# Column sums of a similarity matrix moved from TensorE to ScalarE and GpSimd in a fused attention and FFN layer

**Profile.** One profiled execution on the slowest core, in us unless ns is written; L12 is line 12 of the kernel. 1 busy time (PEld: TensorE's weight loads), 2 busy tenths in 40 slices (PEclk: granted clock), 3 DMA queues, 4 the chain that ended last, 5 costly groups with the idle time before them and its releaser, 6 DMA issues.

```text
span 681.5 us, 10333 instructions; the slowest of 8 cores (678.3 to 681.5 us)
## 1 busy us (share of the span) xinstructions
PE 660.3 (97%) x3384; PEld 307.9 (45%) x3384; DVE 296.5 (44%) x662; ACT 330.6 (49%) x443; POOL 113.1 (17%) x117
## 2 busy tenths in 40 slices
PE   2979999999999999999999999999999999999998
PEld 1535543444444444444445444344444444444443
DVE  5846335633564285347423443440352226136131
ACT  4644313883587188448810000288347708825750
POOL 1221440002400520240042000000240051024001
PEclk9979999999999999999999999999999999999999
DMA  7989897322441455146242000000240051024003
GB/s 248 295 109 132 118 237 133 116 71 93 169 171 64 155 186 154 50 168 204 76 154 93 1 1 0 1 2 1 63 184 1 0 186 63 1 92 155 1 1 123
DMA packets 25266, 69.40 MB, mean 102 GB/s; under 512 B 2688, under 2 KB 7808, under 8 KB 25216
## 3 DMA queue, kind: packets, MB, share of 16 engines
q1 hardware_dynamic: 12384, 43.02, 20.1%
q0 software_dynamic: 12688, 25.69, 16.0%
q10 hardware_dynamic: 144, 0.03, 0.0%
HBM read 61.40 MB, written 16.78 MB: 115 GB/s over the span
## 4 chain that ended last, share of the span: by engine, by line
PE 95%; DVE 2%; DMA 1%; issue 1%; ACT 1%; DVEq 0%; POOL 0%; ACTq 0%; POOLq 0%
PE s L315 17%; PE s L389 16%; PE q L356 16%; PE s L403 16%; PE s L348 16%; PE s L335 4%; PE s L396 4%; PE tb L259 2%; PE q L281 1%; DMA stage<-x 1%; DVE bnout L489 1%; DVE bnout L490 1%; PE q L340 1%; PE q L272 0%; PE q L288 0%
## 5 line engine op out<-in xcount | busy, mean ns | idle before, releaser
L815 ACT ACTIVATE hb<-s,fb1c 128x512 bf16<-128x512 f32 x256 | 172.1, 688 | 95.8 <-PE s L348 95.7
L356 PE MATMUL q<-hb,u2sb 128*128 128x512 bf16 x512 | 148.5, 380 | 0.0
L348 PE MATMUL s<-pT,v1sb 128*128 128x512 bf16 x512 | 148.4, 379 | 0.0
L315 PE MATMUL s<-xT 128*128 128x512 bf16 (+3 forms) x640 | 127.3, 355 | 0.8 <-ACT xT L709 0.8
L389 PE MATMUL s<-w2sb,xT 128*128 128x512 bf16 x512 | 117.1, 379 | 0.0
L403 PE MATMUL s<-w2sb,cf 128*128 128x512 bf16 x512 | 117.0, 379 | 0.0
L610 DVE TENSOR_TENSOR stage<-s,stage 128x512 f32<-128x512 f32 x64 | 42.0, 687 | 123.9 <-PE s L403 123.9
L901 POOL DMA_DIRECT2D out<-stage x31 | 17.8, 573 | 442.4 <-DVE stage L610 437.1
L315 PEld LDWEIGHTS s<-xT 128*128 128x128 bf16 x640 | 59.1, 100 | 61.9 <-issue 10.1
L893 POOL TENSOR_TENSOR stage<-stage,b2b 128x1024 f32<-128x1024 f32 x32 | 76.1, 2378 | 58.4 <-DMA stage<-x 58.0
L553 DVE SCALAR_TENSOR_TENSOR cf<-s,bc 128x512 bf16<-128x512 f32 (+2 forms) x80 | 47.9, 610 | 71.0 <-PE s L315 63.3
(11 more groups left out here) (73 smaller groups left out, 405.9 us busy)
## 6 DMA issues: line engine op xcount, KB each, us to landing
stage<-x SPq DMA_DIRECT2D x80, 512.0 KB, 4.5
out<-stage POOLq DMA_DIRECT2D x31, 512.0 KB, 3.4
w2sb<-W POOLq DMA_DIRECT2D x8, 512.0 KB, 24.2
v1sb<-V POOLq DMA_DIRECT2D x4, 512.0 KB, 11.8
u2sb<-U POOLq DMA_DIRECT2D x4, 512.0 KB, 11.7
b2b<-b SPq DMA_DIRECT2D x1, 512.0 KB, 14.0
u1sb<-U POOLq DMA_DIRECT2D x1, 512.0 KB, 8.4
v2sb<-V POOLq DMA_DIRECT2D x1, 512.0 KB, 37.7
```

What stands on the lines that cost most here:

```text
L315: ins = e.matmul(sbank[bank][:, 0:w], own[:, dc * 512 + s_ * 128:dc * 512 + (s_ + 1) * 128], other[:, dc * 512:dc * 512 + w], start=(dc == ...
L348: ins = e.matmul(sbank[bank][:, :], v1sb[:, rc * 4096 + fc * 128:rc * 4096 + (fc + 1) * 128], pT[t][:, rc * 512:(rc + 1) * 512], start=(rc ...
L356: ins = e.matmul(qbank[rc][:, :], u2sb[:, fc * 256 + rc * 128:fc * 256 + (rc + 1) * 128], hbf[fc % 4][:, :], start=(fc == 0), stop=(fc == 31))
L815: e.activation(out=hbf[fc % 4][:, :], in_=sbank[bank][:, :], func=AFT.Gelu_apprx_tanh, bias=fb1c[:, fc:fc + 1]).then_inc(s_free[bank], 1)
```

**Starting point.**

| | before |
|---|---|
| time, median of 3 | 683.3 us (682.95 to 683.49) |
| profiled execution, its own time | 683.07 us |
| its span (slowest core; cores 678.3 to 681.5) | 681.5 us |
| TensorE busy | 660.3 us (97%) |
| VectorE busy | 296.5 us (44%) |
| ScalarE busy | 330.6 us (49%) |
| GpSimd busy | 113.1 us (17%) |
| granted TensorE clock, core by core | 0.994 to 0.997 |

**Task.**

```python
xn = layernorm(x)                                   # x (16, 2048, 1024) f32
# part A, called with xn
sq = sum(xn * xn, -1, keepdims=True)
normed = xn * rsqrt(maximum(sq, 1e-12))
sim = einsum('bnd,bmd->bnm', normed, normed)        # 2048 x 2048 per sequence, symmetric
counter = sum(relu(sim), -1, keepdims=True)
counter = softplus(counter @ W1 + b1)               # W1 (1, 1024)
A = concatenate([xn, counter], -1) @ W2             # W2 (2048, 1024)
# part F, called with xn
P = xn @ U1                                         # U1 (1024, 256)
H = gelu(P @ V1 + fb1)                              # V1 (256, 4096)
F = (H @ U2) @ V2 + b2                              # U2 (4096, 256), V2 (256, 1024)
return x + A + F
```

**Patch.** The column sums leave TensorE. ScalarE multiplies each chunk by r of its rows into one of four fp32 buffers (`below`), and GpSimd adds it to an fp32 accumulator of 128 x 2048 in the room of `cf` (`add_below`). The chunks that VectorE leaves lie in twelve buffers (`hb` and `pT`) in place of eight. At the end VectorE adds the row sums on a diagonal to the accumulator, splits the whole into two bf16 halves, and TensorE's products with ones (bf16, two per group of 512) both sum over the 128 partitions and spread; they stand at steps 8, 9, 12 and 13 of the first FFN group. ScalarE makes the first batch's bias itself, tile by tile for the first twelve tiles, and r comes in six groups in place of five. In the first batch VectorE takes the statistics of the second batch's first four tiles before it copies the counters out, and the order of statistics and rows is new.

```diff
-SCALES = ((0, 1), (1, 2), (2, 3), (3, 4), (4, 5), (5, 6), (6, 8), (8, 10), (10, 12), (12, 14), (14, 16))
-FACTORS = ((0, 4), (4, 6), (6, 8), (8, 12), (12, 16))
+SCALES = tuple((i, i + 1) for i in range(12)) + ((12, 14), (14, 16))
+ROW_AT = (3, 5, 7, 9, 10, 12)
+SPREAD_AT = (8, 9, 12, 13)
+SIM_BUFS = 12
+FACTORS = ((0, 4), (4, 6), (6, 8), (8, 10), (10, 12), (12, 16))
...
+    scaled = [sb(f"scaled{i}", [128, 512]) for i in range(4)]
...
-    relu = [cf[:, i * 512:(i + 1) * 512] for i in range(8)]
+    acc = cf[:, :].bitcast(F32)
...
+    simbuf = hbf + [p[:, h * 512:(h + 1) * 512] for p in pT for h in range(2)]
+    halves = [[v[:, :].bitcast(BF16)[:, s * 512:(s + 1) * 512] for s in range(2)] for v in scaled]
...
# TensorE
-                    if len(pend) == 6:
-                        for _ in range(4):
-                            column_sum(b, *pend.pop(0), False)
-                    if k < g or s_ > 0:
-                        pend.append((i, k))
-                if s_ == 2 and g > 0:
-                    row_sums(b, g - 1)
...
-        def spread(b, g, dst, done):
-            e.matmul(dst[:, :], onesf[32 * g:32 * g + 2, :], crows[32 * g:32 * g + 2, :],
-                     start=True, stop=True).then_inc(done, 1)
+        def spread(b, k):
+            bank = k % 2
+            e.wait_ge(tb_free[bank], spread_use(b, k) - 1)
+            e.wait_ge(sum_split, 4 * b + k + 1)
+            for part in range(2):
+                ins = e.matmul(tbank[bank][:, :], onesb[:, :], halves[k][part], start=(part == 0), stop=(part == 1))
+            ins.then_inc(tb_full[bank], 1)
...
# VectorE
+                if before:
+                    e.wait_ge(scale_done, before)
+                e.scalar_tensor_tensor(out=simbuf[n % SIM_BUFS][:, 0:w], in0=sbank[bank][:, 0:w], scalar=0.0,
...
+        def whole_sums(b):
+            def part(k):
+                return bc[:, k * 512:(k + 1) * 512]
+
+            own = identbf[:, :].unsqueeze(1).to_broadcast([128, 4, 128])
+            for k in range(4):
+                ins = e.tensor_tensor(out=part(k).rearrange("p (j f) -> p j f", j=4), in0=own,
+                                      in1=csum[:, 4 * k:4 * k + 4].unsqueeze(2).to_broadcast([128, 4, 128]),
+                                      op=MUL)
+            settle(ins)
+            for k in range(4):
+                e.wait_ge(acc_done, CH[b, 15, 3][1] + 1)
+                ins = e.tensor_tensor(out=part(k), in0=part(k), in1=acc[:, k * 512:(k + 1) * 512], op=ADD)
+            settle(ins)
+            for k in range(4):
+                ins = e.tensor_copy(halves[k][0], part(k))
+            settle(ins)
+            for k in range(4):
+                e.tensor_tensor(out=halves[k][1], in0=part(k), in1=halves[k][0], op=SUB).then_inc(sum_split, 1)
+
+        def counters(b, k):
+            e.wait_ge(tb_full[k % 2], spread_use(b, k))
+            e.tensor_copy(bc[:, k * 512:(k + 1) * 512], tbank[k % 2][:, :]).then_inc(tb_free[k % 2], 1)
...
+            whole_sums(b)
+            if b == 0:
+                for i in range(4):
+                    stats(1, i, i % 2, loads_before(i, False))
+                column_math(0)
+            for k in range(4):
+                counters(b, k)
...
# ScalarE
             e.activation(out=nr[0][:, j0:j1], in_=i2[:, j0:j1], func=AFT.Sqrt).then_inc(inv_done, 1)
+            e.wait_ge(inv_done, n + 1)
+            e.activation(out=y2[:, j0:j1], in_=nr[0][:, j0:j1], func=AFT.Copy, scale=-1.0).then_inc(inv_minus, 1)
+            e.wait_ge(inv_minus, n + 1)
+            for i in range(j0, j1):
+                ins = e.activation(out=biasn[0][:, i:i + 1], in_=m2[:, i:i + 1, 0], func=AFT.Copy,
+                                   scale=y2[:, i:i + 1])
+            ins.then_inc(stat_done[0], 1)
...
+        def below(b, i):
+            if b == 0:
+                e.wait_ge(r_done, next(m for m, (_, j1) in enumerate(FACTORS) if i < j1) + 1)
+            for k in range(i // 4 + 1):
+                w = below_width(i, k)
+                if w:
+                    chunk, n, _ = CH[b, i, k]
+                    if n >= 4:
+                        e.wait_ge(acc_done, n - 3)
+                    e.wait_ge(s_free[R["sim", b, i, k][0]], sims_freed[b, i, k])
+                    e.activation(out=scaled[n % 4][:, 0:w], in_=simbuf[chunk % SIM_BUFS][:, 0:w], func=AFT.Copy,
+                                 scale=nr[b][:, 16 + i:17 + i]).then_inc(scale_done, 1)
+
         def projected(b, t):
+            e.wait_ge(scale_done, CH[b, 15, 3][1] + 1)
...
# GpSimd
+        def add_below(b, i):
+            if i == 1:
+                e.wait_ge(acc_zero, b + 1)
+            for k in range(i // 4 + 1):
+                w = below_width(i, k)
+                if w:
+                    n = CH[b, i, k][1]
+                    e.wait_ge(scale_done, n + 1)
+                    part = acc[:, k * 512:k * 512 + w]
+                    if (b, i, k) in acc_before:
+                        e.wait_ge(acc_done, acc_before[b, i, k])
+                    e.tensor_tensor(out=part, in0=part, in1=scaled[n % 4][:, 0:w], op=ADD).then_inc(acc_done, 1)
...
+        e.memset(acc, 0.0).then_inc(acc_zero, 1)
         r_parts(0)
...
         r_parts(1)
-        bias(6)
         r_parts(2)
+        add_below(0, 1)
+        r_parts(3)
+        add_below(0, 2)
         load_u1()
...
+            if n == 15:
+                for i in range(1, 16):
+                    add_below(1, i)
+                e.wait_ge(sum_split, 8)
```

More of the change, by code:

```diff
@@ L23 @@
 ZCAP = 30.0
-SCALES = ((0, 1), (1, 2), (2, 3), (3, 4), (4, 5), (5, 6), (6, 8), (8, 10), (10, 12), (12, 14), (14, 16))
-FACTORS = ((0, 4), (4, 6), (6, 8), (8, 12), (12, 16))
+SCALES = tuple((i, i + 1) for i in range(12)) + ((12, 14), (14, 16))
[3 more added lines that the diff above has]
+FACTORS = ((0, 4), (4, 6), (6, 8), (8, 10), (10, 12), (12, 16))
+NF = len(FACTORS)
 VAR_MIN = 1e-5 * 1e-12 / D / (1.0 - 1e-12 / D)
@@ L49, in ring_table, with below_width @@
     return at
+def below_width(i, k):
+    return 512 if k < i // 4 else (i % 4) * 128
 def chunk_numbers():
-    at, n = {}, 0
+    at, n, m, upto = {}, 0, 0, []
     for b in range(NB):
@@ L56, in chunk_numbers @@
             for k in range(i // 4 + 1):
-                at[b, i, k] = n
-                n += 1
+                has = below_width(i, k) > 0
+                at[b, i, k] = (n, m if has else None, upto[n - SIM_BUFS] if n >= SIM_BUFS else 0)
+                n, m = n + 1, m + has
+                upto.append(m)
     return at
@@ L101, in build_program @@
     identbf = sb("identbf", [128, 128], BF16)
-    onesf = sb("onesf", [128, 128])
+    onesb = sb("onesb", [128, 128], BF16)
     w1c = sb("w1c", [128, 8])
@@ L158, in build_program @@
     s_free = [sem(f"s_free{i}") for i in range(4)]
[L159 to L163, removed]
+    acc_zero = sem("acc_zero")
+    scale_done = sem("scale_done")
+    acc_done = sem("acc_done")
+    row_done = sem("row_done")
+    sum_split = sem("sum_split")
     z_ready = sem("z_ready")
@@ L173, in build_program @@
     p_split = sem("p_split")
-    mean_minus = sem("mean_minus")
+    inv_minus = sem("inv_minus")
     last_stored = sem("last_stored")
@@ L183, in tb_use, with spread_use @@
     def tb_use(b, i):
-        return 9 * b + i // 2 + 1
+        return 10 * b + i // 2 + 1
+    def spread_use(b, k):
+        return 10 * b + 8 + k // 2 + 1
     def freed_before(e, key):
-        _, _, prev = R[key]
+        bank, _, prev = R[key]
         if prev is not None:
             what, value = prev
-            e.wait_ge(out_done if what == "out" else s_free[R[key][0]], value)
+            e.wait_ge(out_done if what == "out" else s_free[bank], value)
     def bank_full(e, key):
@@ L202, in build_program, with loads_before @@
     b2bc, _ = bass.broadcast_tensor_aps(b2[0:1, :], b2b[:, :])
+    def loads_before(i, again):
+        g, j = i // 4, i % 4
+        return 16 * (2 + 4 * g + (2 if again else 0) + j // 2 + 1)
     def res_slot(n):
@@ L229, in sync_program @@
                 if g == 0 and j < 2:
-                    e.wait_ge(xn_full[0], 16)
+                    e.wait_ge(xn_full[0], 13 + j)
                 elif j < 2:
@@ L265, in r_rows @@
             e.wait_ge(r_split[b], m + 1)
-            if 5 * b + m > 0:
-                e.wait_ge(rb_copied, 5 * b + m)
+            if NF * b + m > 0:
+                e.wait_ge(rb_copied, NF * b + m)
             if b == 1:
@@ L275, in r_rows @@
             ins.then_inc(rb_full, 1)
[L277 to L291, removed]
         def sims(b):
-            pend = []
             if b == 0:
@@ L299, in sims @@
                 if b == 0:
-                    if i in (3, 5, 7, 9, 13):
-                        r_rows(0, (3, 5, 7, 9, 13).index(i))
+                    if i in ROW_AT:
+                        r_rows(0, ROW_AT.index(i))
                     if i < 15:
@@ L304, in sims @@
                 e.wait_ge(tb_free[i % 2], tb_use(b, i))
-                if b == 1 and i == 0:
```

(214 more changed lines are left out.)

5 lines of the change are left out of this document (1 added, 4 removed).

**Outcome.** About level: a run takes 0.41% less time than it did.

| | before | after |
|---|---|---|
| time, median of 7 runs | 683.3 us (682.95 to 683.98) | 680.4 us (679.7 to 681.9) |
| ratio | | 0.9959, 95% interval 0.9947 to 0.997 |
| profiled execution, its own time | 683.07 us | 679.74 us |
| its span | 681.5 us | 678.2 us |
| TensorE busy | 660.3 us | 640.4 us |

The account below looks back on a forecast made before the run. TensorE, busy 97% of the span, was taken to bound the kernel. From 683.3 us, 18.4 us of TensorE work in both batches and a net 1 us in the first came off: 664 us, range 658 to 671.

Parts of the forecast that it names:

- The step that failed: Second batch, after its last row: about 10 us of VectorE sums, hidden behind 21 us of projections and FFN steps.
- What leaves TensorE: Per batch: column sums 6.5 us, row sums 1.2, fp32 spreads 3.2, less bf16 spreads 1.7; net 9.2 us.
- GpSimd's rate: Similarities: a GpSimd add of 512 takes 1.2 us, against 1.73 us per similarity chunk.
- The early part: First batch: 2 to 4 us of stalls in rows 4 to 8 against 3 to 5 us won; net about -1 us.
- gap and half-speed stretch: First batch: part of the gap before 39.7 us and of the half-speed stretch behind it goes, 3 to 5 us.
- the forecast's prices: TensorE's sums: eight 512-column products 1.73 us, a group of row sums 0.31 us, an fp32 spread 1.05 us.
- The strongest way to slower: First batch: chain VectorE, ScalarE, GpSimd locks up; over 20 us of stalls, 686 us; chance of slower 0.04.

**Why the prediction was wrong.**

The forecast was 664 us; the kernel took 680.4 us.

- **Main cause.** In the first batch the change has VectorE take the second batch's statistics and column arithmetic (18.7 us, of which 7.5 us wait for tiles of x) before it copies the counters out of PSUM. TensorE's third spread of the counters over the partitions needs that copy, and TensorE stood still for 11.5 us, and the products behind the wait ran at half speed, which cost another 2.0 us. With this placement alone put into the old kernel, it took 699.7 us, 2.5% longer, with a wait of 13.9 us. With VectorE's same work interleaved so that no deadline is missed, the changed kernel took 670.8 us in place of 680.4. The wait was that long because the sums in front of the statistics were late too: with GpSimd's adds cut to half their width (half of the column sums left out) and the statistics where the change has them, the wait was 5.1 us and the kernel took 670.6 us.
- **The step that failed** is a term put at nothing: VectorE's work behind the last row of the first batch. The prediction counted it for the second batch alone ("about 10 us of VectorE work on the sums, while projections and the first eight FFN steps give 21 us, so that is hidden") and looked only at ScalarE and GpSimd in the first. It holds in the second batch, where the sums took 10.4 us and no wait is seen. In the first batch VectorE had 10 us of sums, begun 8 us late behind GpSimd's adds, plus 18.7 us of statistics: its first counter copy began at 130.0 us, and TensorE needed it at 119.5 us. The statistics stand in the diff between the sums and the copies, and the prediction did not add them there.
- **Putting the order back is not enough.** With the counters copied first, as before the change, the kernel took 673.5 us: TensorE reached the first output group at 135.4 us, where in the kernel before it came at 144.3 us, and there waited 4.6 us for tiles that VectorE had not yet normalised. The gain on TensorE had used up VectorE's slack; both deadlines have to be met.
- **What leaves TensorE was priced within a tenth.** 9.2 us per batch were forecast. The second batch saved 8.5 us, and the first was 10.3 us ahead when its FFN began, 1.7 us of spreads still to come.
- **GpSimd's rate was misjudged by what else it does.** An add of 512 took 1.27 us (1.2 forecast) and one of ScalarE's scalings 0.72 us (0.58 forecast), but with the weight loads that GpSimd issues between the adds it was busy without a break from 70 us and ended 10.5 us after the last similarity. ScalarE waited for it (15.0 us in 15 pieces up to 150 us), which once kept TensorE waiting for a tile, 2.1 us at 77.9 us. Halving the adds' width gave 3.4 us on top of the interleaved kernel (670.8 to 667.4 us) and 4.2 us with the counters copied first (673.5 to 669.3 us).
- **The early part** was forecast as a net gain of 1 us: 2 to 4 us of stalls in rows 4 to 8 against 3 to 5 us of gap and half-speed stretch. TensorE's waits between 12 and 118 us went from 6.8 to 8.4 us, the two longest 2.1 us each, ending at 16.5 and 77.9 us and so not in those rows. The half-speed stretch after 40 us (granted clock 0.72 from 40 to 50 us, 2.8 us' worth) is gone (1.00), but the slow start lasts longer: eight transposes still took 1.06 us at 21.0 us, and before they took 0.63 us from 18.3 us on. The projections began 6.8 us sooner (91.7 in place of 98.6 us). By the forecast's prices 7.1 us of sums had been removed up to there (7.7 less 0.6 that lay behind that point), by what the second batch saved 6.5 us, so the net was between 0.3 us lost and 0.3 us won.
- **The strongest way to slower** named over 20 us of stalls from the chain of VectorE, ScalarE and GpSimd in the rows of similarities. Where VectorE's statistics are out of the way, GpSimd's adds cost the 3 to 4 us above; the large wait was on VectorE's queue, behind those rows.
- **Not all of the forecast is there even without waits.** In the interleaved kernel no wait on VectorE is left, yet its slowest core, of the first die, is granted 0.81 to 0.98 of full speed between 80 and 130 us and needs 667.7 us, against 663.8 us on a core of the other die with 1.3 us' worth of lower clock in place of 5.6. The kernel before had 1.00 on all eight cores there, and so had the kernel with counters first and half-width adds, with TensorE as busy. No run isolates what lowers the clock; the interleaved kernels also ran on another chip than that one, where the kernel before kept its mean clocks of 0.994 to 0.997.

**What to carry to other kernels.**

When work leaves the bounding engine, list for every place where that engine waits for another what the other must finish first, in its program order, and compare with the new, earlier arrival; a saving of 10 us moves each deadline forward by 10 us. Work put "where the helper is idle anyway" is only free if nothing behind it in that queue is waited for; split it at its own load waits and put the awaited copies between. A helper's rate has to include the DMA issues in its queue.

**What the runs showed of the hardware.**

A VectorE product of 128 x 16 numbers with both inputs in SBUF took 8.1 us in the first batch, from 93.24 us to 101.34 us, when the last of GpSimd's back-to-back adds began, and 0.17 us in the second batch. On the other cores it took 6.4 to 8.1 us in the first batch, and with half-width adds, between which GpSimd had gaps, 0.18 us on all eight. The clamps of the similarity chunks, with one input in PSUM and one in SBUF, kept their 0.69 us beside the adds. The Trainium skill, "SBUF — State Buffer", section "Who interferes with whom", says that a VectorE instruction with two SBUF inputs contends with a GpSimd instruction that reads SBUF, and calls the port pair that the two engines share an exclusive lock. The trace agrees, and here the block lasted over about seven of eight adds, not one (8.1 us against 1.27 us for an add of 512). It cost at most 2.5 us: the step behind the next products needs the last add, which ended at 102.25 us, and it began at 104.78 us. No run changes this alone.

In the interleaved kernel granted clocks between the two levels of 1.2 and 2.4 GHz show in stretches in which TensorE never stands still: 0.81 from 90 to 100 us, and products of the spreads took 437 ns in place of 379 ns at 0.85 to 0.87. The Trainium skill, "TensorE: Matmul & The Clock Gate", section "Seeing it yourself", tells of a peak-current limit that takes a whole die to 13/16 of its clock, 0.81, under dense products on three of its cores. The 0.81 and the difference between the dies agree with that. Other rows do not. The kernel before had 1.00 from 70 to 130 us on all eight cores, with TensorE as busy on each. In the interleaved kernel the clock was back at 1.00 from 130 us with TensorE still busy. With half-width adds on top, cores 0 and 1 had 1.00 from 90 to 130 us while cores 2 and 3 of the same die had 0.81 to 0.96. No run here takes load off the other cores, so whether it is this limit stays open.
